# Spreading the first half's layer-2 rows into PSUM by TensorE, with its first contraction ahead of the second pair's sums

## The chip, the cores and the metric

One core of one Trainium2 chip. The metric is the device time of one execution in microseconds, the median of three runs of the same program; lower is better.

## The reference

1024 examples with 32 fields each look up 16-wide rows in 32 tables. Three layers of a compressed interaction network follow, each an einsum over pairs of rows, then a small dense tower.

```
e = jnp.stack([tbl_0[ids[:, 0]], ..., tbl_31[ids[:, 31]]], axis=1)      # (1024, 32, 16)
x0 = xk = e
for W in (W0, W1, W2):                       # (32, 32, 64), (32, 64, 64), (32, 64, 64)
    xk = relu(einsum('bmd,bhd,mhk->bkd', x0, xk, W))
    outs.append(sum(xk, axis=2))             # (1024, 64) per layer
h = concatenate([outs[0], outs[1], outs[2], dense_ctx], axis=1)         # (1024, 208)
h = relu(h @ W_top1 + b_top1); h = relu(h @ W_top2 + b_top2); y = h @ W_top3
```

## The kernel before

**Tiling.** The batch is cut into 16 "pairs" (PAIRS), each of 64 examples times 16 dimensions = 1024 columns (COLS). Layers 1 and 2 multiply each of the 32 rows of x0 with each of the 64 rows of the layer before it. VectorE forms these products into a ring of four tiles `prod` (RING = 4), and TensorE contracts them with the weights into one PSUM bank per layer (`acc[1]`, `acc[2]`). A pair has 8 product steps per layer. VectorE reads two operands: `xrep`, the replicated rows of x0, which SyncE loads from a DRAM scratch, and the replicated rows of the layer before.

**Halves.** The first three pairs (HALVED = 3) are worked in halves c = 0, 1 of 512 columns, four product steps u for each half and layer. In this text (1,p,c,u) stands for step u of half c of pair p in layer 1, and (2,p,c,u) for the same in layer 2. VectorE's `half_products` (L557 to L569 of the profile hold the two multiplications) makes step u and adds one to `prod_ready`; TensorE's `half_contract` (L781) takes it in 16 matmuls and adds one to `prod_used`. A product step waits until the step four before it is used. `first1(p)` is 16p and `first2(p)` is 16p + 8 here, the counts at which a pair's layer begins.

**Where the replicated rows come from.** For layer 1 of the halved pairs TensorE spreads `y[0]` into PSUM (`spread_first`, `spread`, both through `spread_rows`, L756): a matmul with a 0/1 matrix writes each of 32 rows four times, and VectorE reads the products' second operand from PSUM (the rows `prod<-xrep,banks`). For layer 2 the rows of `y[1]` are copied by DMA into `yrep2` in SBUF (`replicate`, L200): two transfers issued by ScalarE in `half_relu1` (s = 0) and two by SyncE in `half_rows2` (s = 1) for each half; semaphore `yrep2_half[c]` counts 64 for a half. VectorE then reads both operands from SBUF (`prod<-xrep,yrep`).

**PSUM.** Eight banks. Before: `acc[0..2]` are banks 0, 1, 2, `mlp` is bank 3, `sums` banks 4 to 7. The very first half's spread rows for layer 1 lie in banks 2 and 3, all others' in banks 4 to 7.

**Layer 0 of the next pair.** GpSimd gathers pair after pair (L229, 16 indirect DMAs each, half a pair per semaphore `gathered[slot][c]`). For each next pair TensorE makes sums of embedding rows (`pair_sums(0, p+1, kk)`, kk = 0, 1; 16 matmuls each, L688), ScalarE squares them (`squares_of`, L387) and TensorE weighs the squares (`layer0`, own squares L718, the rest L707) into `acc[0]`; `relu0` (L415) writes `y[0]`. `pair_sums(.., 0)` waits until the pair is gathered, `pair_sums(.., 1)` until the first two squares are read out of the banks.

**Order of the work.** Each engine's order is written out by hand. For pair 0 TensorE runs: the layer-1 contractions of half 0, then (1,0,1,0) to (1,0,1,3), `pair_sums(0,1,0)`, (2,0,0,0), (2,0,0,1), `pair_sums(0,1,1)`, (2,0,0,2), `layer0` of pair 1, (2,0,0,3), `spread(1)`, (2,0,1,0) to (2,0,1,3), then layer 1 of pair 1. VectorE runs (1,0,0,u), (1,0,1,u) with one row reduction `reduce_d` (L595) between, (2,0,0,u) with the reduction of `y[1]` after u = 2, (2,0,1,u), then pair 1. SyncE's queue at that point: `store_half(1,0)` (x0 of the next pair to the scratch, after its gather), `half_rows2(0,0)`, `store_half(1,1)`, `half_rows2(0,1)`, a wait for `yrep2_half[1]`, then the 16 loads `load_half(1, c)` (L267) of pair 1.

Of the kernel before, what the change touches and what calls it, by code (L numbers as in the profile page):

```python
# [18 lines left out]
CCOLS = GCOLS // 2  # L19
COLS = QUADS * GCOLS  # L20
HALF = COLS // 2
# [3 lines left out]
TS, SS = FIELDS // 4, UNITS // 32  # L25
# [4 lines left out]
HALVED = 3  # L30
# [8 lines left out]
def cin_tower(nc, ids, table, pick, spread, back, w0_ab, w0_diag, w1, w2, dense, wt1, bt1, wt2, bt2, wt3, out):  # L39
# [6 lines left out]
    with ctx:  # L46
# [3 lines left out]
        def sem(name):  # L50
            return ctx.enter_context(nc.semaphore(name))
# [36 lines left out]

        banks = ctx.enter_context(nc.psum_tensor("banks", [P, 8, HALF], F32))
        acc = [banks[:, n, :] for n in range(3)]
        mlp = banks[:, 3, :]
        sums = [banks[:, 4 + q, :] for q in range(QUADS)]

        def rows(p, c):

            if p == 0 and c == 0:
                return banks[:, 2:2 + SS, :].rearrange("p s (g x) -> p s g x", g=2)
            at = 2 * CCOLS * c  # L100
            return banks[:, 4:4 + 2 * SS, at:at + 2 * CCOLS].rearrange("p (s g) x -> p s g x", g=2)

        own_acc = mlp[:, 0:UNITS]
        h1_acc = mlp.rearrange("p (m g) -> p m g", m=MLP1 // P)
# [17 lines left out]
        yrep2_half = [sem(f"yrep2_half{c}") for c in range(2)]  # L122
        spread_step = sem("spread_step")
        spread_done = sem("spread_done")
        pick_in = sem("pick_in")
        spread_in = sem("spread_in")
        w0_in = sem("w0_in")
# [39 lines left out]
        def first2(p):  # L167
            return 16 * p + 8 if isinstance(p, int) and (p < HALVED or p == PAIRS - 1) else 16 * p + 16
# [66 lines left out]
        def _(sp):  # L235
# [34 lines left out]
            def store_half(p, c):  # L270
                sp.wait_ge(gathered[p][c], GATHERED)
                store_chunk(p, c, True)

            def half_rows2(p, c):

                sp.wait_ge(relued[1] if c else relued1_half, p + 1)
                if p >= 2:
                    sp.wait_ge(prod_ready, first2(p - 2) + TS)
                replicate(sp, yrep2[p % 2], y[1], yrep2_half[c], range(SS) if p and c else (1,), c)
# [36 lines left out]
            load_half(0, 0, range(TS - 2, TS))  # L316
            store_half(0, 1)
            load_half(0, 1)
            for c in range(2):
                store_half(1, c)  # L320
                half_rows2(0, c)

            sp.wait_ge(yrep2_half[1], REPLICATED)
            for c in range(2):
# [8 lines left out]

            load_xrep(3, 0, 1, lambda t: first2(1) + TS, range(0, 2))
            half_rows2(2, 0)
            sp.wait_ge(yrep2_half[0], REPLICATED * 3)
            load_xrep(3, 0, 1, lambda t: first2(1) + TS, range(2, 5))
            half_rows2(2, 1)
            sp.wait_ge(yrep2_half[1], REPLICATED * 3)
# [36 lines left out]
        def _(act):  # L376
# [50 lines left out]
            def half_relu1(p, c):  # L427
                act.wait_ge(prod_used, first1(p) + TS // 2 * (c + 1))
                if p:
                    act.wait_ge(reduced[1], p)  # L430
                    act.wait_ge(yrep2_half[c], REPLICATED * p)
                at = 2 * CCOLS * c
                nc.scalar.activation(y[1][:, at:at + 2 * CCOLS], acc[1][:, at:at + 2 * CCOLS],
                                     ACT.Relu).then_inc(relued[1] if c else relued1_half, 1)
                if p and c:
                    return
                act.wait_ge(relued[1] if c else relued1_half, p + 1)
                if p >= 2:
                    act.wait_ge(prod_ready, first2(p - 2) + TS)
                replicate(act, yrep2[p % 2], y[1], yrep2_half[c], (0,), c)  # L440

            def relu1(i, n):
                p, _, _, par, half = pair(i, n)
                act.wait_ge(prod_used, first1(p) + TS)
                act.wait_ge(reduced[1], p)
                if isinstance(p, int) and p == HALVED:
                    for c in range(2):
                        act.wait_ge(yrep2_half[c], REPLICATED * p)
                else:
                    act.wait_ge(yrep2_in[1 - par], REPLICATED * (half - 1))  # L450
                nc.scalar.activation(y[1][:], acc[1][:], ACT.Relu).then_inc(relued[1], 1)  # L451
                act.wait_ge(relued[1], p + 1)

                act.wait_ge(prod_ready, first2(p - 2) + TS)
                replicate(act, yrep2[par], y[1], yrep2_in[par])
# [97 lines left out]
        def _(dve):  # L553
# [6 lines left out]
            def half_products(at, u, c, xr, rows_of_half):  # L560

                if not (isinstance(at, int) and at + u < RING):
                    dve.wait_ge(prod_used, at + u - RING + 1)
                x_u = xr[:, 2 * u:2 * u + 2, HALF * c:HALF * c + HALF]
                width = 2 * CCOLS
                tiles = bass.AP(x_u.tensor, x_u.offset, [x_u.ap[0], [COLS, 2], [0, SS], [width, 2], [1, width]])
                rows_u = bass.AP(rows_of_half.tensor, rows_of_half.offset,
                                 [rows_of_half.ap[0], [0, 2], *rows_of_half.ap[1:]])
                nc.vector.tensor_tensor(prod[u][:].rearrange("p t (s g x) -> p t s g x", s=2, g=2), tiles, rows_u,  # L569
                                        ALU.mult).then_inc(prod_ready, 1)  # L570
# [12 lines left out]
                        reduce_d(m, of)  # L583

            def half_layer2(p, c, between):
                dve.wait_ge(yrep2_half[c], REPLICATED * (p + 1))
                for u in range(TS // 2):
                    half_products(first2(p) + TS // 2 * c, u, c, xrep[p % 2],
                                  yrep2[p % 2][:, :, HALF * c:HALF * c + HALF].rearrange("p s (g x) -> p s g x", g=2))
                    for m, of in between.get(u, ()):  # L590
                        reduce_d(m, of)

# [38 lines left out]
            for p in range(HALVED):  # L631
                half_layer1(p, 0, {1: ((0, p),)} if p else {})
                half_layer1(p, 1, {0: ((2, 0),)} if p == 1 else {} if p else {1: ((0, 0),)})
                half_layer2(p, 0, {} if p + 1 == HALVED else {2: ((1, p),)})
                half_layer2(p, 1, {})
            reduce_d(2, 1)
            layer1(0, 3, {1: ((1, 2),), 3: ((0, 3),), 5: ((2, 2),)})
            layer1(0, 4, {1: ((1, 3),), 5: ((0, 4),)})
# [34 lines left out]
        def _(pe):  # L673
# [76 lines left out]
                    mm = weigh(k, c)  # L750
                mm.then_inc(layer0_done if c else layer0_half, 1)

            def spread_rows(s, g, to, cols):

                at = UNITS * g + 32 * s
                return nc.tensor.matmul(to, spread_sb[at:at + 32, :], y[0][at:at + 32, cols], start=True, stop=True)  # L756

            def spread_first():

                pe.wait_ge(relued0_half, 1)  # L760
                for g in range(2):
                    for s in range(SS):
                        mm = spread_rows(s, g, rows(0, 0)[:, s, g, :], slice(0, 2 * CCOLS))
                    mm.then_inc(spread_done if g else spread_step, 1)
                    if g == 0:
                        pe.wait_ge(spread_step, 1)

            def spread(p, some=range(2)):
                pe.wait_ge(relued[0], p + 1)
# [27 lines left out]
            def half_layer2(p, c, u):  # L797
                if u == 0 and c == 0 and p:
                    pe.wait_ge(relued[2], p)
                half_contract(first2(p) + TS // 2 * c, u, w2_sb, acc[2], c)  # L800
# [125 lines left out]
            spread(0, (1,))  # L926
            half_layer1(0, 0, 2)
            half_layer1(0, 0, 3)
            for p in range(HALVED):
                for c in range(0 if p else 1, 2):  # L930
                    for u in range(TS // 2 - c):
                        half_layer1(p, c, u)
                if p:

                    pe.wait_ge(prod_ready, first1(p) + TS)
                    pair_sums(0, p + 1, 0)
                half_layer1(p, 1, TS // 2 - 1)
                if p == 0:
                    pair_sums(0, 1, 0)
                if p + 1 < HALVED:  # L940
                    half_layer2(p, 0, 0)
                    if p == 0:
                        half_layer2(p, 0, 1)
                    pair_sums(0, p + 1, 1)
                    if p:
                        half_layer2(p, 0, 1)
                    half_layer2(p, 0, 2)
                    for k in range(SUMS + 1):
                        layer0(0, p + 1, k)
                    half_layer2(p, 0, 3)  # L950
                    spread(p + 1)
                    for u in range(TS // 2):
                        half_layer2(p, 1, u)
                else:

                    pair_sums(0, p + 1, 1)
                    half_layer2(p, 0, 0)
                    for k in range(SUMS + 1):
                        layer0(0, p + 1, k)
                    for u in range(1, TS // 2):  # L960
                        half_layer2(p, 0, u)
                    half_layer2(p, 1, 0)
                    pair_sums(0, p + 2, 0)
                    for u in range(1, TS // 2):
                        half_layer2(p, 1, u)
# [80 lines left out]
```

## Time and profile before

| | |
|---|---|
| three runs | 639.87, 640.06, 646.93 us; median 640.06 |
| the profiled execution, its own time | 639.04 us |
| its span in the trace | 637.2 us (1.84 us lie around it) |
| busy: TensorE matmul, VectorE, GpSimd, ScalarE | 97%, 94%, 70%, 18% |
| mean granted TensorE clock | 0.997 |

Times in the trace are counted from the span's start. Busy shares are of the span; an engine's idle time costs only where that engine is the one that the rest waits for. In the rows, the first number is the start, the second the length of the stretch from its first start to its last end, xN the count of instructions in it, and the square brackets tell how long the engine sat idle before it and what it waited for. PE is TensorE, DVE VectorE, ACT ScalarE, POOL GpSimd, SP SyncE; SPq and ACTq are DMA issues by SyncE and ScalarE.

### The profile page before, as it was taken

Reading aid. Unit: us, or ns where it says so; the run is one execution under the profiler, and the core shown is the slowest. Engines: PE = TensorE matmul, PEld = TensorE weight load, DVE = VectorE, ACT = ScalarE, POOL = GpSimd, SP = SyncE. Lnnn points to the kernel's source line nnn. Section 1 sums busy time; section 2 is a strip of 40 time slices with the busy share of each in tenths; the row PEclk is TensorE's granted clock in tenths of the full one; section 3 lists DMA queues with packets and bytes.
Section 4 is the critical chain, followed back from the end, with each engine's and each line's share of the span. In section 5 each row is a group of like instructions: output and inputs, shape, how many; then the busy total and the mean of one; then the engine's idle time right before and its main releaser. Section 6 shows DMA issues by size and latency. Waiting matters only on the chain.

```text
span 637.2 us, 9658 instructions
## 1 busy us (share of the span) xinstructions
PE 615.2 (97%) x3785; PEld 262.2 (41%) x3788; DVE 596.6 (94%) x316; ACT 114.3 (18%) x193; POOL 448.4 (70%) x262
## 2 busy tenths in 40 slices
PE   7879999999999999999999999999999999999998
PEld 3445655554334333443334333343334333343443
DVE  1597999979999999999999999999999999999995
ACT  0302020221201203121121302122030310210101
POOL 5778788788888888888888888888888882000000
PEclk9999999999999999999999999999999999999999
DMA  6667247679438093653809266380936639092200
GB/s 194 166 170 239 66 95 261 211 203 319 99 93 319 13 311 99 206 207 89 321 12 337 73 182 234 78 331 9 288 127 198 214 84 318 14 318 83 69 13 0
DMA packets 60883, 106.18 MB, mean 167 GB/s; under 512 B 16049, under 2 KB 28193, under 8 KB 60850
## 3 DMA queue, kind: packets, MB, share of 16 engines
q1 hardware_dynamic: 34946, 73.48, 32.7%
q10 hardware_dynamic: 17712, 30.13, 16.2%
q0 software_dynamic: 8192, 2.11, 3.7%
q8 instruction: 23, 0.38, 0.3%
q14 instruction: 10, 0.08, 0.0%
HBM read 72.42 MB, written 2.10 MB: 117 GB/s over the span
## 4 chain that ended last, share of the span: by engine, by line
PE 65%; DVE 12%; issue 11%; ACTq 5%; POOL 2%; DMA 2%; ACT 1%; SPq 1%; DVEq 0%
PE banks L808 38%; DVE prod L557 8%; PE banks L781 8%; PE banks L707 7%; PE banks L688 5%; ACTq L200 4%; DVE prod L569 3%; POOL emb L229 2%; PE banks L827 2%; PE banks L718 2%; DVE zt L595 1%; PE banks L819 1%; DMA xrep<-x_scratch 1%; SPq L267 1%; PE banks L834 1%
## 5 line engine op out<-in xcount | busy, mean ns | idle before, releaser
L229 POOL DMA_INDIRECT emb<-in_table,rows_sb x256 | 447.4, 1748 | 78.0 <-issue 77.1
L557 DVE TENSOR_TENSOR prod<-xrep,yrep 128x2048 f32<-128x2048 f32 x207 | 460.0, 2288 | 3.8 <-DMA yrep<-y 2.0
L808 PE MATMUL banks<-prod,w_sb 128*64 128x512 f32 x1664 | 377.7, 595 | 5.4 <-DVE prod L557 3.9
L808 PEld LDWEIGHTS banks<-prod,w_sb 128*64 128x64 f32 x1664 | 115.0, 137 | 230.6 <-issue 199.2
L781 PE MATMUL banks<-prod,w_sb 128*64 128x256 f32 x768 | 88.3, 384 | 3.7 <-DVE prod L569 1.7
L387 ACT ACTIVATE squares<-banks 128x1024 f32<-128x1024 f32 x60 | 58.2, 1023 | 76.7 <-PE banks L688 76.7
L781 PEld LDWEIGHTS banks<-prod,w_sb 128*64 128x64 f32 x768 | 54.0, 138 | 37.6 <-issue 8.5
L569 DVE TENSOR_TENSOR prod<-xrep,banks 128x2048 f32<-128x2048 f32 x24 | 53.5, 2282 | 11.5 <-DMA xrep<-x_scratch 9.8
L707 PE MATMUL banks<-squares,w_sb 128*64 128x512 f32 (+1 forms) x272 | 63.6, 569 | 0.2 <-ACT squares L397 0.2
L569 DVE TENSOR_TENSOR prod<-xrep,yrep 128x2048 f32<-128x2048 f32 x24 | 53.6, 2287 | 5.2 <-PE banks L781 3.7
L688 PE MATMUL banks<-emb,pick_sb 32*128 32x256 f32 (+1 forms) x544 | 37.7, 394 | 3.9 <-issue 2.5
L688 PEld LDWEIGHTS banks<-emb,pick_sb 32*128 32x128 f32 x544 | 24.3, 188 | 26.6 <-issue 23.0
L707 PEld LDWEIGHTS banks<-squares,w_sb 128*64 128x64 f32 x272 | 19.1, 137 | 34.3 <-issue 29.1
L595 DVE TENSOR_REDUCE zt<-y 128x512 f32 (+1 forms) x47 | 32.0, 681 | 0.0
L415 ACT ACTIVATE y<-banks 128x512 f32<-128x512 f32 x15 | 9.0, 599 | 121.4 <-PE banks L707 121.4
L461 ACT ACTIVATE y<-banks 128x512 f32<-128x512 f32 x15 | 9.0, 599 | 87.6 <-PE banks L808 65.8
L451 ACT ACTIVATE y<-banks 128x512 f32<-128x512 f32 x13 | 7.8, 597 | 73.1 <-PE banks L808 43.1
L718 PE MATMUL banks<-own,w_own 128*64 128x256 f32 (+1 forms) x136 | 17.3, 375 | 0.0
L679 PE MATMUL banks<-pick_sb 128*128 128x512 bf16 x38 | 11.8, 470 | 4.2 <-DMA pick_sb<-in_pick 4.0
L827 PEld LDWEIGHTS banks<-h,wt_sb 128*128 128x128 f32 x112 | 13.0, 191 | 6.7 <-ACT h L467 4.2
L819 PEld LDWEIGHTS banks<-feat,wt_sb 128*128 128x128 f32 (+1 forms) x112 | 13.0, 190 | 5.7 <-issue 5.7
L827 PE MATMUL banks<-h,wt_sb 128*128 128x128 f32 x112 | 14.4, 281 | 0.7 <-ACT h L467 0.5
(49 smaller groups left out, 94.9 us busy)
## 6 DMA issues: line engine op xcount, KB each, us to landing
xrep<-x_scratch SPq DMA_DIRECT2D x112, 512.0 KB, 7.1
yrep<-y ACTq DMA_DIRECT2D x102, 256.0 KB, 7.7
xrep<-x_scratch SPq DMA_DIRECT2D x32, 256.0 KB, 4.3
emb<-in_table,rows_sb POOLq DMA_INDIRECT x256
yrep<-y SPq DMA_DIRECT2D x16, 128.0 KB, 2.7
x_scratch<-emb SPq DMA_DIRECT2D x52, 32.0 KB
w_sb<-in_w ACTq DMA_DIRECT2D x2, 512.0 KB, 6.0
yrep<-y ACTq DMA_DIRECT2D x8, 128.0 KB, 2.6
```

The lines of the kernel that those rows point to most:

```text
L200: engine.dma_start(dst[:, s, to:to + width], bass.AP(src.tensor, src.offset + (UNITS * g + 32 * s) * pitch + at, [[pitch, 32], [0, 4], [1, ...
L229: nc.gpsimd.indirect_dma_start(emb[slot][:, j * DIM:j * DIM + DIM], None, table, bass.IndirectOffsetOnAxis(ap=rows_sb[:, JS * p + j:JS * p ...
L387: nc.scalar.activation(squares[:, 2 * kk + k, :].rearrange("p (q x) -> p q x", q=QUADS), banks[:, 4:4 + QUADS, GCOLS * k:GCOLS * k + GCOLS ...
L557: nc.vector.tensor_tensor(prod[t % RING][:], xr[:, t:t + 1, :].to_broadcast([P, SS, COLS]), yr[:], ALU.mult).then_inc(prod_ready, 1)
L569: nc.vector.tensor_tensor(prod[u][:].rearrange("p t (s g x) -> p t s g x", s=2, g=2), tiles, rows_u, ALU.mult).then_inc(prod_ready, 1)
L595: nc.vector.tensor_reduce(zt[:, n, bass.ds(p, 1), :].rearrange("u o r -> u (o r)"), y[n][:].rearrange("p (r d) -> p r d", d=DIM), AXX, ALU ...
L688: return nc.tensor.matmul(sums[q][:, at:at + cols.stop - cols.start], pick_sb[FIELDS * q:FIELDS * q + FIELDS, P * k:P * k + P], emb[slot][ ...
L707: mm = nc.tensor.matmul(acc[0][UNITS * g:UNITS * g + UNITS, at:at + width], w0_sb[:, k, :], squares[:, k, HALF * g + at:HALF * g + at + wi ...
L718: nc.tensor.matmul(to, w0_own[:, q, :], of, start=(q % 2 == 0), stop=False)
L781: mm = nc.tensor.matmul(to[UNITS * g:UNITS * g + UNITS, 2 * CCOLS * c:2 * CCOLS * c + 2 * CCOLS], w[:, 2 * u + t, s, :], prod[u][:, t, HAL ...
L808: mm = nc.tensor.matmul(to[UNITS * c:UNITS * c + UNITS, :], w[:, t, s, :], prod[t % RING][:, s, HALF * c:HALF * c + HALF], start=(t == 0 a ...
L827: mm = nc.tensor.matmul(h2_acc[:, m, :], wt2_sb[:, k, P * m:P * m + P], h1[:, k, :], start=(k == 0), stop=(k == MLP1 // P - 1))
```

## The change

For the half (p = 0, c = 0) alone, the layer-2 rows come from a new TensorE step `spread_second` (8 matmuls of 256 columns, in two groups with a wait between, writing to banks 1 and 2) instead of the four DMA copies. The PSUM banks are assigned anew so that these two are free: `acc[0..2]` become banks 2, 3, 0, `mlp` bank 1, and the first half's layer-1 rows banks 0 and 1. TensorE runs `spread_second` right after (1,0,0,3). Its order after (1,0,1,3) becomes (2,0,0,0), `pair_sums(0,1,0)`, (2,0,0,1), and on as before. As `acc[0]` (bank 2) now holds rows that VectorE reads, `layer0` of pair 1 waits until VectorE has made (2,0,0,3). VectorE reduces `y[1]` after (2,0,1,0) instead of after (2,0,0,2). SyncE no longer issues `half_rows2(0,0)`, and ScalarE returns from `half_relu1(0,0)` before its two copies; the counts awaited on `yrep2_half[0]` drop by one half.

```
-        acc = [banks[:, n, :] for n in range(3)]
-        mlp = banks[:, 3, :]
+        acc = [banks[:, n, :] for n in (2, 3, 0)]
+        mlp = banks[:, 1, :]
...
-                return banks[:, 2:2 + SS, :].rearrange("p s (g x) -> p s g x", g=2)
+                return banks[:, 0:SS, :].rearrange("p s (g x) -> p s g x", g=2)
...
+        first_rows2 = banks[:, 1:1 + SS, :].rearrange("p s (g x) -> p s g x", g=2)
... SyncE
-            for c in range(2):
-                store_half(1, c)
-                half_rows2(0, c)
+            store_half(1, 0)
+            store_half(1, 1)
+            half_rows2(0, 1)
... ScalarE, half_relu1
-                    act.wait_ge(yrep2_half[c], REPLICATED * p)
+                    if p == 1 and c == 0:
+                        act.wait_ge(spread2_done, 1)
+                    else:
+                        act.wait_ge(yrep2_half[c], REPLICATED * (p if c else p - 1))
...
-                if p and c:
+                if p == c == 0 or p and c:
                     return
... VectorE
             def half_layer2(p, c, between):
-                dve.wait_ge(yrep2_half[c], REPLICATED * (p + 1))
+                if p == c == 0:
+                    dve.wait_ge(spread2_done, 1)
+                    rows2 = first_rows2
+                else:
+                    dve.wait_ge(yrep2_half[c], REPLICATED * (p + 1 if c else p))
...
-                half_layer2(p, 0, {} if p + 1 == HALVED else {2: ((1, p),)})
-                half_layer2(p, 1, {})
+                half_layer2(p, 0, {2: ((1, p),)} if 0 < p < HALVED - 1 else {})
+                half_layer2(p, 1, {} if p else {0: ((1, p),)})
... TensorE
+            def spread_second():
+
+                pe.wait_ge(relued[0], 1)
+                pe.wait_ge(relued1_half, 1)
+                for g in range(2):
+                    for s in range(SS):
+                        mm = spread_rows(s, g, first_rows2[:, s, g, :], slice(0, 2 * CCOLS), 1)
+                    mm.then_inc(spread2_done if g else spread2_step, 1)
+                    if g == 0:
+                        pe.wait_ge(spread2_step, 1)
...
             half_layer1(0, 0, 3)
+            spread_second()
...
-                if p == 0:
-                    pair_sums(0, 1, 0)
                 if p + 1 < HALVED:
                     half_layer2(p, 0, 0)
                     if p == 0:
+                        pair_sums(0, 1, 0)
                         half_layer2(p, 0, 1)
...
                     half_layer2(p, 0, 2)
+                    if p == 0:
+
+                        pe.wait_ge(prod_ready, first2(0) + TS // 2)
                     for k in range(SUMS + 1):
                         layer0(0, p + 1, k)
```

## Rows read from the trace of the kernel before

**Rows 1.** The page's first part: busy time and share of the span by engine.

```profile
PE 615.2 (97%) x3785; PEld 262.2 (41%) x3788; DVE 596.6 (94%) x316; ACT 114.3 (18%) x193; POOL 448.4 (70%) x262
```

**Rows 2.** The chain that ended last, in order of time: start, length, what.

```profile
23.04 3.00 DMA emb<-in_table,rows_sb
...
42.95 1.95 PE banks L781 x16
44.90 2.50 issue
```

**Rows 3.** Timeline of TensorE's matmuls, 37 to 78 us.

```profile
37.45 7.45 PE L781 MATMUL banks<-prod,w_sb 128*64 128x256 f32 x64 [0.48 <-ACT y L433]
47.40 2.08 PE L688 MATMUL banks<-emb,pick_sb 32*128 32x256 f32 x16 [2.50 <-issue]
49.41 4.38 PE L781 MATMUL banks<-prod,w_sb 128*64 128x256 f32 x32
53.72 1.15 PE L688 MATMUL banks<-emb,pick_sb 32*128 32x256 f32 x16
...
56.57 1.03 PE L718 MATMUL banks<-own,w_own 128*64 128x256 f32 x8
...
60.87 1.90 PE L781 MATMUL banks<-prod,w_sb 128*64 128x256 f32 x16
62.70 1.15 PE L756 MATMUL banks<-y,spread_sb 32*128 32x256 f32 x16
63.77 14.03 PE L781 MATMUL banks<-prod,w_sb 128*64 128x256 f32 x128
```

**Rows 4.** Timeline of VectorE, 42 to 71 us.

```profile
42.82 6.69 DVE L569 TENSOR_TENSOR prod<-xrep,yrep 128x2048 f32<-128x2048 f32 x3
...
50.02 9.06 DVE L569 TENSOR_TENSOR prod<-xrep,yrep 128x2048 f32<-128x2048 f32 x4
62.81 2.29 DVE L569 TENSOR_TENSOR prod<-xrep,yrep 128x2048 f32<-128x2048 f32 x1 [3.73 <-PE banks L781]
65.86 4.49 DVE L569 TENSOR_TENSOR prod<-xrep,banks 128x2048 f32<-128x2048 f32 x2 [0.76 <-PE banks L781]
```

**Rows 5.** Windows: stretch, its length, busy us by engine, then clock, DMA share, GB/s.

```profile
20.00:22.00 2.00, 1.75 (x10) 0.91 (x12) 0.00 (x0) 0.00 (x0) 1.39 (x3) 1.00 1.05 278
48.00:50.00 2.00, 2.00 (x20) 1.16 (x14) 2.00 (x2) 0.42 (x1) 1.70 (x2) 0.50 0.52 113
50.00:52.00 2.00, 2.00 (x18) 1.25 (x16) 2.00 (x2) 1.52 (x2) 1.70 (x2) 0.78 0.34 72
...
75.00:100.00 25.00, 23.87 (x210) 13.50 (x206) 25.00 (x14) 5.55 (x8) 20.73 (x15) 1.00 0.46 121
```

**Rows 6.** Timeline of TensorE: the first half's spread for layer 1.

```profile
20.02 1.47 PE L756 MATMUL banks<-y,spread_sb 32*128 32x256 f32 x8 [0.48 <-ACT y L403]
```

**Rows 7.** Timeline of ScalarE, 44 to 52 us.

```profile
44.95 0.39 ACT L433 ACTIVATE y<-banks 128x256 f32<-128x256 f32 x1 [7.55 <-PE banks L781]
...
47.42 0.42 ACT L383 ACTIVATE own<-emb 128x256 f32<-128x256 f32 x1 [2.09 <-DMA emb<-in_table,rows_sb]
49.58 1.94 ACT L387 ACTIVATE squares<-banks 128x1024 f32<-128x1024 f32 x2 [1.74 <-PE banks L688]
```

**Rows 8.** Timeline of GpSimd: pair 1's last two gathers.

```profile
42.35 0.94 POOL L229 DMA_INDIRECT emb<-in_table,rows_sb  x1 [0.30 <-issue]
43.60 2.32 POOL L229 DMA_INDIRECT emb<-in_table,rows_sb  x1 [0.30 <-issue]
```

**Rows 9.** Timeline of SyncE's queue, 47 to 63 us.

```profile
47.94 1.21 SPq L200 DMA_DIRECT2D yrep<-y  x2
51.21 11.36 SPq L267 DMA_DIRECT2D xrep<-x_scratch  x16
```

**Rows 10.** Views by tile: time to landing of the yrep copies, then of the xrep loads.

```profile
DMA to landing us min/median/max: 2.6/2.6/2.8
...
DMA to landing us min/median/max: 2.9/4.4/9.9
```

More of the change, by code:

```diff
@@ L124, in cin_tower @@
         spread_done = sem("spread_done")
+        spread2_step = sem("spread2_step")
+        spread2_done = sem("spread2_done")
         pick_in = sem("pick_in")
@@ L335, in _ @@
             half_rows2(2, 0)
-            sp.wait_ge(yrep2_half[0], REPLICATED * 3)
+            sp.wait_ge(yrep2_half[0], REPLICATED * 2)
             load_xrep(3, 0, 1, lambda t: first2(1) + TS, range(2, 5))
@@ L447, in relu1 @@
                     for c in range(2):
-                        act.wait_ge(yrep2_half[c], REPLICATED * p)
+                        act.wait_ge(yrep2_half[c], REPLICATED * (p if c else p - 1))
                 else:
@@ L585, in half_layer2 @@
             def half_layer2(p, c, between):
-                dve.wait_ge(yrep2_half[c], REPLICATED * (p + 1))
+                if p == c == 0:
[3 more added lines that the diff above has]
+                    dve.wait_ge(yrep2_half[c], REPLICATED * (p + 1 if c else p))
+                    rows2 = yrep2[p % 2][:, :, HALF * c:HALF * c + HALF].rearrange("p s (g x) -> p s g x", g=2)
                 for u in range(TS // 2):
-                    half_products(first2(p) + TS // 2 * c, u, c, xrep[p % 2],
-                                  yrep2[p % 2][:, :, HALF * c:HALF * c + HALF].rearrange("p s (g x) -> p s g x", g=2))
+                    half_products(first2(p) + TS // 2 * c, u, c, xrep[p % 2], rows2)
                     for m, of in between.get(u, ()):
@@ L751, in first_layer0, with spread_rows @@
                 mm.then_inc(layer0_done if c else layer0_half, 1)
-            def spread_rows(s, g, to, cols):
+            def spread_rows(s, g, to, cols, n=0):
                 at = UNITS * g + 32 * s
-                return nc.tensor.matmul(to, spread_sb[at:at + 32, :], y[0][at:at + 32, cols], start=True, stop=True)
+                return nc.tensor.matmul(to, spread_sb[at:at + 32, :], y[n][at:at + 32, cols], start=True, stop=True)
             def spread_first():
```

## The prediction, made before the changed kernel ran

> **What bounds the kernel now.** I read four views in this order: the page, the chain that ended last, the timelines of each engine around the edit, and the windows with the granted clock. The page says that TensorE is busy for 97% of the span and VectorE for 94% [rows 1]. With two engines this full, a gain is only real if both of them move earlier, and a shift that both take is carried to the end, since neither has idle time to give away.
>
> The chain shows where TensorE isn't full: after (1,0,1,3), which ends at 44.90, it idles 2.50 us [rows 2]. Its next work is `pair_sums(0,1,0)` at 47.40 [rows 3], and ScalarE's first read of the same pair begins at 47.42 on the gather's arrival [rows 7], so the wait is for the gather. The windows add a second loss: the granted clock is 0.50 in 48 to 50 us (the level of 1.2 GHz) and 0.78 on average in 50 to 52, after the engine had stood still, where it is 1.00 (2.4 GHz) elsewhere [rows 5]. From 47.40 to 77.80 TensorE has no gap [rows 3]. VectorE runs ahead of it, fills the ring of four and stops twice: 3.73 us before (2,0,1,3) at 62.81 and 0.76 us before (1,1,0,0) at 65.86 [rows 4]. After that VectorE is the full engine (25.00 us of 75 to 100 [rows 5]). So the edit is worth what it takes from the start of (1,1,0,0) at 65.86, and that start hangs on TensorE.
>
> **The change part by part: TensorE replayed.** Unit prices from full-clock rows: eight contractions take 14.03 us, 1.75 each [rows 3]; 16 matmuls of pair sums 1.08 (53.72 to 56.57 holds them and one contraction, 2.85 - 1.77) [rows 3]; `layer0` 4.30, from 56.57 to 60.87 [rows 3]; `spread(1)` 1.07, from 62.70 to 63.77 [rows 3].
>
> The new `spread_second` has no row, but its twin has: 8 matmuls of the same form in the same two groups with a wait between took 1.47 us [rows 6]. Bounds: below, half of the 16-matmul spread, 0.54 [rows 3]; above, 1.47 with a second start wait of 0.48 [rows 6], 1.95. I take 1.47, the same form. It begins at 37.45, where (1,0,1,0) begins now, since both wait for the same relu [rows 3].
>
> - 37.45 to 38.92: `spread_second`.
> - 38.92 to 45.92: (1,0,1,0) to (1,0,1,3), 4 x 1.75. Before, these took 7.45 because the last one had to wait for its product and began at 42.95 [rows 2, 3]; now that product is there first. So the spread costs 1.02 net, not 1.47.
> - 45.92 to 47.67: (2,0,0,0). Its product starts at 42.82 and is done by 45.1 [rows 4]. This is the work that fills the old idle stretch.
> - 47.67 to 48.75: `pair_sums(0,1,0)`. The gather landed at 47.40 already [rows 7], so there is nothing to wait for, with 0.27 us to spare even if it gets no faster.
> - 48.75 to 50.50: (2,0,0,1), product done by 47.3 [rows 4].
> - `pair_sums(0,1,1)` needs the first two squares: ScalarE starts about 0.15 after the sums, and takes 1.94 [rows 7], so it begins at 50.9, a small new wait of 0.4, and ends at 51.97.
> - 51.97 to 53.72: (2,0,0,2).
> - `layer0` of pair 1 now waits for VectorE's fourth product. VectorE does three products and one reduction in 7.20 us (42.82 to 50.02), hence 2.20 a product and 0.60 a reduction [rows 4]. As the reduction is moved out from between, the fourth ends at 42.82 + 8.8 + 0.1 = 51.7. Behind this wait stands all of TensorE's queue; it is met 2.0 us before TensorE arrives. 53.72 to 58.02.
> - 58.02 to 59.8: (2,0,0,3), before 60.87 to 62.77.
>
> The sum of terms: idle 2.50 gone; the low clock gone, 0.93 on the pair sums (2.01 against 1.08, start to start) and 0.81 on the two contractions (4.31 against 3.50) [rows 3]; spread 1.02 net; wait for squares 0.4. 2.50 + 1.74 - 1.02 - 0.4 = 2.8 us.
>
> **VectorE replayed.** Its start of (2,0,0,0) stays 42.82: it has no idle time before that, and the spread rows are ready at 38.92. (2,0,1,0) starts at 51.6. It reads the copies of half 1. Relu of half 1 ends 1.0 us later than before (46.36 against 45.34 [rows 7]); ScalarE's two copies follow it; SyncE's two began at 47.94 and let the loads start at 51.21 [rows 9], so the copies landed then. That would be 0.4 us in time even unchanged. Then (2,0,1,0), the moved reduction, (2,0,1,1), (2,0,1,2) until 58.9, and (2,0,1,3) waits for the ring until 59.9: 1.0 us idle instead of 3.73. (1,1,0,0) waits for `spread(1)` (to 60.9) and a contraction of 1.95, thus starts at 62.9 instead of 65.86. The loads of pair 1's x0 begin at 51.21 at the latest and land 4.4 us after issue as a median [rows 9, 10], so the first are in place.
>
> **What is removed at no price.** Four copies of 128 KB: ScalarE and SyncE wait for TensorE's next step and for gathers there, and VectorE's row at 42.82 has no idle time before it, so it never waited for them [rows 4]. Costed at nothing, they would cost only if (2,0,0,0) had waited. VectorE reading from PSUM instead of SBUF: one product with both operands in SBUF took 2.29 (62.81); two with one operand in PSUM took 4.49 (65.86), which is 2.20 from start to start and 2.29 for the last [rows 4]; the same, so nothing.
>
> **The gathers.** The last gather of pair 1 lasts 2.32 us, the one before it 0.94 [rows 8]; between them VectorE goes over to products with both operands in SBUF (42.82) [rows 4]. If that is the cause, this gather now takes 0.94; a gather at 23.04 landed 3.00 after its start [rows 2], which gives 46.6 instead of 47.4, and copies and loads 0.7 us earlier. The bounds are nothing and 0.8 us of margin; the sum doesn't use it.
>
> The Trainium skill, "SBUF — State Buffer", "Who interferes with whom", says that a VectorE instruction with two SBUF inputs contends with a GpSimd instruction that reads SBUF. By it the gathers during (2,0,0,u) become short, by a reading that blames the queues they stay long; the sum is 2.8 either way, but by the rule the margin before `pair_sums(0,1,0)` is 1.1 us instead of 0.3, and I hold a wait there for less likely.
>
> **Sum.** The span goes from 637.2 to 634.4, the profiled execution's own time from 639.04 to 636.2. The median of the runs shown is 640.06, 1.0 above that execution; by the same 2.8 it becomes 637.3, my forecast, a gain of 0.4%. A measurement of this kernel tells about 2% from no change, so this will count as the same.
>
> **The rivals.**
> *The clock falls elsewhere.* TensorE now pauses twice near 37 to 39 us (0.48 before the spread, about the same within). If it comes back at the lower level, an episode like the present one costs 1.74, and the time is 640.06 - 1.1 = 639.0. Against it: the twin with the same two pauses ran at 1.00 [rows 5, 6]. Beside that, the Trainium skill, "TensorE: Matmul & The Clock Gate", "A second HAM failure mode: psum-queue depth-cycling", tells of a kernel whose small pauses between groups of matmuls kept taking its clock down; by it the sum would be 1.1, by the twin's row 2.8.
>
> *The gain is given back later.* The shift of 2.8 may be eaten by something that doesn't move with the two engines, such as the gathers of pairs 2 to 4, which run on GpSimd's own pace. That gives 640.1. Against it: GpSimd is 70% busy [rows 1] and gets faster, if anything.
>
> *More is gained.* VectorE's two stops add up to 4.49 [rows 4]. If the spread hides wholly and the squares come sooner, all of it goes: 635.6.
>
> *Slower: the copies of half 1 come late.* VectorE needs them at 51.6, can lose 1.0 before TensorE notices, and at 55.4 the whole gain is gone. The xrep loads took up to 9.9 us to land [rows 10]; a copy issued by SyncE at 47.9 that took as long would land at 57.8, and the kernel would be 2.4 slower than before, 642.5. Against it: the yrep copies themselves took 2.8 at most [rows 10], and pair 1's loads are issued only after these copies [rows 9].
>
> **How the numbers follow.** Forecast 0.62, clock 0.13, given back 0.14, more 0.06, slower 0.05. The forecast's own range is 636.3 to 638.3 (spread 0.54 to 1.95, squares' wait 0 to 0.4, run to run some tenths). The range 635.4 to 640.8 takes in all but the slower case and leaves room for medians that differ by some tenths; I hold it for 0.85. None of the cases reaches 12.8 us: faster 0.01, same 0.98, slower 0.01.
>
> **What would show it.** Right: TensorE without a gap from 37.45 on beyond 0.5 us, clock 1.00 in 46 to 52, (2,0,0,0) at 46, (2,0,0,3) done near 59.8, VectorE's stop before (2,0,1,3) near 1.0 us, (1,1,0,0) near 62.9, gathers of 0.94 until 51.6, and a span of 634.4. Wrong: a clock below 1.00 in 38 to 52, a VectorE wait for a DMA at 51.6, a TensorE wait for VectorE before `layer0`, or (1,1,0,0) at 62.9 and yet a span near 637.

## The result, and the profile after

In 22 executions of each kernel the changed one took 638.64 us in the median (637.05 to 641.55), the one before 643.93 (639.56 to 650.17): ratio 0.993, 95% interval 0.9909 to 0.995. Two repetitions, each beside new executions of the kernel before, gave 637.47 against 638.58 (0.9968, 0.9936 to 1.0000) and 637.47 against 639.66 (0.9967, 0.9933 to 1.0001). By 2% that is the same. The median lies 1.3 us above the forecast of 637.3, inside the range of 635.4 to 640.8 and 0.3 outside the narrower one of 636.3 to 638.3. That it is so near is partly luck: the forecast starts from the 640.06 of three executions, where 22 give 643.93, and takes off 2.8 us, where this comparison shows 5.3; the two errors partly cancel. (The ratios leave out executions more than 1.5% above a kernel's fastest; medians and counts here are of all.) More telling than the medians is where the executions lie: above 642 us there are 15 of 22 of the kernel before and none of 22 of the changed one; in the two repetitions 10 of 35 and 10 of 29 against none of 12 and none of 12.

The profiled execution after took 637.19 us, its span 635.1 against 637.2. TensorE's timeline around the edit:

```profile
37.20 1.46 PE L769 MATMUL banks<-y,spread_sb 32*128 32x256 f32 x8 [0.58 <-ACT y L441]
38.59 7.13 PE L805 MATMUL banks<-prod,w_sb 128*64 128x256 f32 x64
45.97 1.95 PE L805 MATMUL banks<-prod,w_sb 128*64 128x256 f32 x16 [0.24 <-DVE prod L578]
47.84 1.15 PE L701 MATMUL banks<-emb,pick_sb 32*128 32x256 f32 x16
48.92 1.95 PE L805 MATMUL banks<-prod,w_sb 128*64 128x256 f32 x16
51.12 1.15 PE L701 MATMUL banks<-emb,pick_sb 32*128 32x256 f32 x16 [0.26 <-issue]
52.20 1.95 PE L805 MATMUL banks<-prod,w_sb 128*64 128x256 f32 x16
53.98 1.03 PE L731 MATMUL banks<-own,w_own 128*64 128x256 f32 x8
...
58.28 1.90 PE L805 MATMUL banks<-prod,w_sb 128*64 128x256 f32 x16
```

Against [rows 3]: the spread took 1.46, the idle 2.50 and the long sums (2.08) are gone, and (2,0,0,3) starts at 58.28 instead of 60.87. The granted clock of the windows agrees; it was 0.50 in 48 to 50 us [rows 5]:

```profile
46.00:48.00 2.00, 2.00 (x20) 1.18 (x24) 2.00 (x1) 0.53 (x2) 1.66 (x2) 1.00 0.25 42
48.00:50.00 2.00, 2.00 (x26) 1.34 (x28) 2.00 (x2) 0.91 (x2) 1.39 (x3) 1.00 0.94 211
```

VectorE and GpSimd (start, length) after:

```profile
39.24 13.27 DVE L578 TENSOR_TENSOR prod<-xrep,banks 128x2048 f32<-128x2048 f32 x6
52.42 2.29 DVE L578 TENSOR_TENSOR prod<-xrep,yrep 128x2048 f32<-128x2048 f32 x1
...
60.22 2.29 DVE L578 TENSOR_TENSOR prod<-xrep,yrep 128x2048 f32<-128x2048 f32 x1 [0.52 <-PE banks L805]
63.27 4.49 DVE L578 TENSOR_TENSOR prod<-xrep,banks 128x2048 f32<-128x2048 f32 x2 [0.76 <-issue]
```

```profile
43.54 0.94 POOL L234 DMA_INDIRECT emb<-in_table,rows_sb  x1 [0.31 <-issue]
...
52.28 0.94 POOL L234 DMA_INDIRECT emb<-in_table,rows_sb  x1 [0.30 <-issue]
53.53 1.99 POOL L234 DMA_INDIRECT emb<-in_table,rows_sb  x1 [0.30 <-issue]
```

(1,1,0,0) starts at 63.27 against 65.86 [rows 4], 2.6 earlier. And the gathers stay at 0.94 until 52.28 and lengthen in the first one after VectorE took up products with two SBUF operands at 52.42. Of the 2.6 the end kept 2.1: at a tower step at 195.33 TensorE waited 0.88 us for ScalarE, which had taken 5.63 us to issue four copies just before, against 4.61 in the kernel before.

### The profile page after: what moved, and what is told of

It reads as the page before. It is cut to its first block, busy times and chain, and to the rows that moved or that the text cites. A ratio compares the mean times of both kernels' runs of the same rounds, so it can differ in the third digit from the quotient of the medians.

```text
span 635.1 us, 9671 instructions
## 1 busy us (share of the span) xinstructions
PE 613.9 (97%) x3793; PEld 261.2 (41%) x3796; DVE 596.7 (94%) x316; ACT 114.2 (18%) x193; POOL 446.4 (70%) x262
## 4 chain that ended last, share of the span: by engine, by line
PE 73%; DVE 9%; issue 8%; ACTq 3%; POOL 2%; DMA 2%; ACT 1%; SPq 1%; DVEq 0%
PE banks L832 45%; PE banks L720 8%; PE banks L805 8%; PE banks L701 5%; DVE prod L566 4%; DVE prod L578 3%; ACTq L205 3%; PE banks L731 2%; POOL emb L234 2%; PE banks L851 2%; PE banks L843 2%; DVE zt L608 1%; DMA xrep<-x_scratch 1%; SPq L272 1%; PE banks L858 1%
## 5 line engine op out<-in xcount | busy, mean ns | idle before, releaser
L566 DVE TENSOR_TENSOR prod<-xrep,yrep 128x2048 f32<-128x2048 f32 x207 | 460.1, 2285 | 4.2 <-DMA yrep<-y 2.0
L578 DVE TENSOR_TENSOR prod<-xrep,banks 128x2048 f32<-128x2048 f32 x28 | 62.3, 2281 | 11.8 <-DMA xrep<-x_scratch 10.7
L578 DVE TENSOR_TENSOR prod<-xrep,yrep 128x2048 f32<-128x2048 f32 x20 | 44.8, 2287 | 1.8 <-PE banks L805 1.6
```

The lines of the kernel that those rows point to most:

```text
L566: nc.vector.tensor_tensor(prod[t % RING][:], xr[:, t:t + 1, :].to_broadcast([P, SS, COLS]), yr[:], ALU.mult).then_inc(prod_ready, 1)
```

## The experiments

**First set: which part does it?** Each against the same 35 executions of the kernel before (638.58 median, 635.58 to 645.2, 10 above 642).

*e1_reorder_only*, the new order without the spread:

```
-                if p == 0:
-                    pair_sums(0, 1, 0)
                 if p + 1 < HALVED:
                     half_layer2(p, 0, 0)
                     if p == 0:
+                        pair_sums(0, 1, 0)
                         half_layer2(p, 0, 1)
```

> The kernel before, with (2,0,0,0) moved ahead of pair_sums(0,1,0) and nothing else: the rows still come by DMA. The replay says: (1,0,1,3) ends at 44.9, (2,0,0,0) fills 45.2 to 47.0, the gather (still long, landing near 47.4) costs a wait of 0.4, and without the spread's 1.0 on TensorE everything after is about 3.1 us earlier: (1,1,0,0) at 62.7 instead of 65.86, clock 1.00 in 46 to 52, time 3.1 below the kernel before and 0.3 below the changed one. Rival, the spread makes the gain (rows in PSUM, short gathers): under 1 us gained here, (1,1,0,0) near 65.

Measured 639.32 (637.28 to 649.38), ratio 0.9994 (0.9965 to 1.0024). The start went nearly as expected, (1,1,0,0) at 63.27 instead of 62.7, exactly where the changed kernel has it. Yet the profiled span is 641.9, 6.8 us more than the changed kernel's from the same milestone. That execution, of 643.74, is one of the two of 12 above 642. GpSimd's, then TensorE's timeline of e1 near 240 us show where it goes:

```profile
234.47 2.49 POOL L229 DMA_INDIRECT emb<-in_table,rows_sb  x1 [0.30 <-issue]
```

```profile
238.40 1.94 PE L808 MATMUL banks<-prod,w_sb 128*64 128x512 f32 x8 [0.27 <-DVE prod L557]
241.85 1.15 PE L688 MATMUL banks<-emb,pick_sb 32*128 32x256 f32 x16 [1.51 <-DMA emb<-in_table,rows_sb]
...
317.79 1.15 PE L688 MATMUL banks<-emb,pick_sb 32*128 32x256 f32 x16 [1.42 <-DMA emb<-in_table,rows_sb]
```

TensorE waits for the gather of pair 7, and again for 9, 11, 13 and 15 (1.51, 1.42, 1.18, 1.30, 1.13, together 6.5 us; the profile names no releaser for the last two). In the changed kernel the same gather started at 227.31 and its sums at 240.30, 13.0 later, with no wait:

```profile
227.31 2.48 POOL L234 DMA_INDIRECT emb<-in_table,rows_sb  x1 [0.30 <-issue]
```

In e1 there were only 7.4 us between them, 1.51 of them waited. So both theories of this run failed in part: the early gain was there, and the time wasn't. The waits explain the profiled execution and not the median: the ten executions at or below 642 have a median of 639.2, no lower than those of the kernel before (638.05).

*e2_spread_only*, the changed kernel with the old order:

```
+                if p == 0:
+                    pair_sums(0, 1, 0)
                 if p + 1 < HALVED:
                     half_layer2(p, 0, 0)
                     if p == 0:
-                        pair_sums(0, 1, 0)
                         half_layer2(p, 0, 1)
```

> The changed kernel with TensorE's old order, pair_sums(0,1,0) ahead of (2,0,0,0). If the gather lands at 45.8 as in the changed kernel's trace, TensorE reaches the sums at 45.7 and hardly waits: clock 1.00, and a gain of 2.5 to 2.9 us, the same as the whole change, (1,1,0,0) near 63.2. Then either part alone removes the idle time, the order by filling it, the spread by shortening the gathers and by taking TensorE's time. Rival, the order makes the gain: a wait of 1 us or more stays before the sums, and under 1 us is gained.

Measured 636.97 (635.88 to 640.14), ratio 0.9977 (0.9952 to 1.0001), none of 12 above 642, (1,1,0,0) at 62.73 and no wait before the sums. In TensorE's timeline, the sums at 45.90 follow the contraction at once:

```profile
44.02 1.95 PE L805 MATMUL banks<-prod,w_sb 128*64 128x256 f32 x16 [0.24 <-DVE prod L578]
45.90 1.15 PE L701 MATMUL banks<-emb,pick_sb 32*128 32x256 f32 x16
46.98 3.67 PE L805 MATMUL banks<-prod,w_sb 128*64 128x256 f32 x32
```

The spread alone does all that the change does.

*e3_warm_gap*, the kernel before with warm matmuls in the idle stretch:

```
                 if p == 0:
+                    for _ in range(9):
+                        nc.tensor.matmul(mlp, ones[:, 0:P], ones[:, 0:HALF], start=True, stop=True)
                     pair_sums(0, 1, 0)
```

> The kernel before with nine warm-up matmuls of 512 bf16 columns in the idle time ahead of pair_sums(0,1,0), results unused. The wait for the gather stays, the clock should not fall. If the low clock costs what the rows say (0.93 + 0.81), the sums take 1.15 instead of 2.08, (1,1,0,0) starts 1.7 earlier, at 64.1, and the time is 1.7 lower. Rival, the clock's fall costs nothing in the end because VectorE is the limit: (1,1,0,0) stays at 65.9 and so does the time.

Measured 639.97 (637.68 to 641.13), ratio 0.9988 (0.9957 to 1.0019), (1,1,0,0) at 64.73, clock 1.00. The milestone is 1.1 earlier than in the first trace, but the median isn't better. In this trace the last gather of pair 1 was a short one, so there was no wait left to keep the clock up in: the experiment can't price the clock. None of its 12 lay above 642; the extra matmuls held TensorE for 1.8 us (46.08 to 47.90), which is time that GpSimd gained on it (the table below has this trace), but that this is the reason wasn't tested.

*e4_after_again*, the changed kernel as it is.

> The changed kernel again, on this chip and against the same runs of the kernel before as its parts. The replay gives 2.8 us of gain in the median (0.996); the first comparison gave 0.993. If the kernel before scatters more because its wait for the gather and its clock differ from run to run, the lowest runs differ by 2 to 3 us and the medians by more.

Measured 637.47 (636.30 to 639.53), ratio 0.9968 (0.9936 to 1.0000). The lowest execution of the kernel before, 635.58, lies under its lowest, so the part on lowest executions failed, and the medians differ by 1.1, less than the replay's 2.8. The gain isn't a shift that every execution has.

**Second set: is it GpSimd's lead?** The kernel before: 638.80 in 29 executions, 636.12 to 648.69, 8 above 642.

*e5_spread_more*, a longer spread:

```
             def spread_second():
...
                 pe.wait_ge(relued1_half, 1)
+                for _ in range(4):
+                    for s in range(SS):
+                        spread_rows(s, 0, first_rows2[:, s, 0, :], slice(0, 2 * CCOLS), 1)
```

> The changed kernel with 16 more spread matmuls (the first group's, five times instead of once) ahead of the real ones, about 1.1 to 1.7 us more on TensorE at 37 us. If TensorE's path from 37 us on sets the start of (1,1,0,0), that moves by the same 1.1 to 1.7 from 63.3 (or 62.8) and the time with it. Rival, there was room (TensorE would have waited for the gather or for products anyway): less than 0.5 us.

The stretch took 3.19 us instead of 1.46, and (1,1,0,0) started at 64.53, 1.0 to 1.8 later than in the three traces of the changed kernel (63.27, 62.78 and, below, 63.57). Time 638.27 (637.52 to 641.77), ratio 0.9987 (0.9949 to 1.0025), 0.8 above e4, though on another chip and within the scatter. The replay of TensorE's path holds; that the time follows it isn't shown by this.

*e6_after_gathers_late* and *e7_before_gathers_late*: six additions on GpSimd between the gathers of pairs 1 and 2, in the changed kernel and in the one before.

```
+                if p == 2:
+                    for k in range(6):
+                        nc.gpsimd.tensor_tensor(idle_sb[:, JS:], ids_sb[:, 1 + JS:],
+                                                ids_sb[:, 0:1].to_broadcast([P, BATCH // QUADS - JS]),
+                                                ALU.add).then_inc(idle_step, 1)
+                        pool.wait_ge(idle_step, k + 1)
```

> The changed kernel with six additions on GpSimd between the gathers of pairs 1 and 2, about 5 us in which it gathers nothing; nothing near 45 us depends on them. In the slow execution of e1, with the order alone, GpSimd's gathers ran 5 us later than in the others and TensorE waited for them at every second pair to the end. Theory: GpSimd's lead is what the kernel before lacks in some executions and the spread gives, so taking 5 us of it away brings waits for gathers of pairs 7, 9, 11, ... and executions of 640 to 645 us. Rival, the lead doesn't matter: 636 to 640 as the changed kernel has, and no wait of TensorE for a gather after 60 us.

> The kernel before with the same six additions on GpSimd. Theory of the lead: it is nearer to its limit than the changed one, so nearly all of its executions now wait for gathers, median 643 or more, against 638.6 of the kernel before. Rival: the median stays within 1 us of the kernel before.

e6: 638.93 (636.96 to 657.13), ratio 1.0006 (0.9963 to 1.0049), 3 of 12 above 645: with 4 us of its lead taken, the changed kernel has executions up there again, of which its 46 unmodified ones (22, 12 and 12) had none. But the median lies in the rival's 636 to 640, and the profiled execution, of 638.99, is one without waits; the three slow ones weren't traced. e7: 658.50 (650.53 to 665.07), ratio 1.0246 (1.0161 to 1.0331). But the doses weren't equal, as GpSimd's timelines of e6 and of e7 show:

```profile
44.38 3.88 POOL L231 TENSOR_TENSOR idle_sb<-ids_sb 128x240 int32<-128x240 int32 x6
```

```profile
44.40 15.71 POOL L226 TENSOR_TENSOR idle_sb<-ids_sb 128x240 int32<-128x240 int32 x6
```

0.65 us for each while VectorE reads one operand from PSUM, 2.6 while it reads both from SBUF. e7 alone proves little.

*e8_before_again*, the kernel before as a kernel of its own.

> The kernel before, unchanged, for a second trace and for the size of a difference that is none: the ratio should hold 1.000 in its interval. Theory of the lead: if its profiled execution is one of the slow ones (above 641), its trace has TensorE waiting for gathers of later pairs; if it is one of the fast ones, it has no such wait.

Measured 638.03 (636.98 to 647.05), 5 of 12 above 642, ratio 0.9986 (0.9943 to 1.0028): so a difference of 0.1% or even 0.4% between two medians is none here. Its trace, of an execution of 637.15, is the second trace of the kernel before, and has no wait for a gather, as the theory wanted of a fast one (VectorE, GpSimd, TensorE):

```profile
44.56 6.69 DVE L569 TENSOR_TENSOR prod<-xrep,yrep 128x2048 f32<-128x2048 f32 x3
...
63.41 4.48 DVE L569 TENSOR_TENSOR prod<-xrep,banks 128x2048 f32<-128x2048 f32 x2 [0.55 <-PE banks L781]
```

```profile
43.83 0.94 POOL L229 DMA_INDIRECT emb<-in_table,rows_sb  x1 [0.30 <-issue]
45.08 2.59 POOL L229 DMA_INDIRECT emb<-in_table,rows_sb  x1 [0.30 <-issue]
```

```profile
44.70 1.95 PE L781 MATMUL banks<-prod,w_sb 128*64 128x256 f32 x16 [0.25 <-DVE prod L569]
46.58 1.15 PE L688 MATMUL banks<-emb,pick_sb 32*128 32x256 f32 x16
47.66 3.67 PE L781 MATMUL banks<-prod,w_sb 128*64 128x256 f32 x32
```

Here VectorE starts (2,0,0,0) at 44.56 instead of 42.82, just after the last gather of pair 1 had begun. It had stood still for 3.13 us before 35.18; the loads of x0 issued before that landed 5.0 us after issue as a median, 4.1 in the first trace, and are the likely reason. That gather took 0.94 instead of 2.32 [rows 8], TensorE didn't idle before the sums, their length is the full clock's, and (1,1,0,0) starts at 63.41, as in the changed kernel. The idle 2.50 and the low clock, on which the prediction's sum stands, are a matter of a microsecond between two engines, and there are executions without them. Seven traces have these rows by DMA. Where VectorE's first product from SBUF began before that gather (first trace, e1, e9) the gather took 2.32, 3.02 and 2.82; where the gather began first (e3, e7, e8, e10) it took 0.94.

**Third set: the same dose, and the opposite one.** The kernel before: 639.66 in 29 executions, 636.39 to 647.63, 10 above 642.

*e9_before_less_lead*: as e7 with two additions.

```
-                    for k in range(6):
+                    for k in range(2):
```

> The kernel before with two of the additions on GpSimd instead of six. In e7 six took 15.7 us while VectorE read both operands from SBUF, in e6 only 3.9 while it read PSUM, so e7 took four times the lead that e6 did; two should take about 5 us, the dose of e6. Theory of the lead: the changed kernel with this dose had 3 of 12 executions above 645; the kernel before, which already has 5 of 12 to 9 of 29 above 642, should have most of them there, median 643 or more, and its trace should show TensorE waiting for gathers of every second pair. Rival, only e7's large dose hurts: median within 1 us of the kernel before.

All six executions lie above 642: 648.70 (643.65 to 656.93), ratio 1.0119 (1.0059 to 1.018). Two additions took 4.40 us. TensorE waits for the gathers of pairs 7, 9, 11, 13, 15 (2.17, 1.14, 1.47, 1.21, 1.45). The first of them in its timeline:

```profile
245.12 1.15 PE L696 MATMUL banks<-emb,pick_sb 32*128 32x256 f32 x16 [2.17 <-DMA emb<-in_table,rows_sb]
```

*e10_before_more_lead*: the last eight gathers of pair 2 become plain copies, in the kernel before. It leaves out the lookup of these rows: they are fixed rows of the table, so its output is not the reference's.

```
                 for j in range(JS):
+                    if p == 2 and j >= 8:
+                        nc.gpsimd.dma_start(emb[slot][:, j * DIM:j * DIM + DIM],
+                                            table[P * j:P * j + P, :]).then_inc(gathered[slot][1], 16)
+                        continue
```

> The kernel before with the last eight gathers of pair 2 replaced by plain copies of table rows on the same GpSimd queue (pair 2's second half then has other rows; all counts stay). If such a copy costs GpSimd less than a gather's 1.25 to 2.2 us, GpSimd gains lead after pair 1 and nothing before 60 us changes. Theory of the lead: no execution above 642, median near 637.5, as the changed kernel has. Rival, the slow executions come from the start (the wait before pair_sums(0,1,0), its clock): a quarter to a half of them stay above 642.

The eight copies took 4.34 us in GpSimd's timeline, half of the 8 x 1.25 that gathers of 0.94 need at best:

```profile
63.04 4.34 POOL L230 DMA_DIRECT2D emb<-in_table  x8
```

Measured 637.48 (635.85 to 641.35), ratio 0.9951 (0.9919 to 0.9983), none of 12 above 642. With nothing changed before 60 us and 5 us or more of lead given after it, the kernel before takes the changed kernel's time.

*e11_after_third* and *e12_spread_only_again*, repetitions of e4 and e2 beside them.

> The changed kernel once more, beside e9, e10 and e12 on one chip. Theory: median 637 to 638.5, none above 642, lowest executions no lower than the lowest of the kernel before. Rival (the gain is the shift of 2.6 us in each execution): its lowest lies 2 us under the lowest of the kernel before.

> The changed kernel in TensorE's old order, again, now beside the changed kernel on the same chip. If the spread does the work and the order adds only its wait for the squares (0.26 us), it lies 0 to 0.6 us under the changed kernel, with as few slow executions. Rival, the order helps as well: above it.

e11: 637.47 (636.43 to 641.40), ratio 0.9967 (0.9933 to 1.0001); its lowest is no lower than the 636.39 of the kernel before, as the theory said. e12: 637.85 (635.80 to 640.07), ratio 0.9976 (0.9947 to 1.0005). e2 lay 0.5 below the changed kernel on one chip, e12 0.4 above on another: the order of the two steps makes no difference that can be told. No version here is known to beat the changed kernel.

## Why the prediction was right, and where it wasn't

**The replay of TensorE held.** Spread 1.46 (predicted 1.47), (2,0,0,0) at 45.97 (45.92), the wait for squares 0.26 (0.4), clock 1.00 throughout, (2,0,0,3) from 58.28 (58.02), (1,1,0,0) at 63.27 (62.9). VectorE's stop was 0.52 instead of 1.0, since VectorE itself was 0.8 later at the start ((2,0,1,0) at 52.42 instead of 51.6). The spread's net price of 1.02 wasn't seen: e1 has no spread and reaches (2,0,0,3) at the same 58.28, as it waits for products instead. `layer0`'s new wait cost nothing, and (2,0,1,0) at 52.42 didn't wait for its copies.

**The step that failed is the sum of terms: "idle 2.50 gone; the low clock gone, 0.93 on the pair sums ... and 0.81 on the two contractions".** They were taken from one execution as though every one had them. e8 is an execution of the kernel before without either. e1 has the same early shift as the changed kernel and no lower time. The median's gain, 5.3, 1.1 and 2.2 us in three comparisons, comes at least in large part from elsewhere.

**What stands in its place is a term that was costed at nothing.** Under "The gathers" the prediction saw that one of them would get shorter and wrote "the sum doesn't use it"; under the rival of a gain given back, that GpSimd "gets faster, if anything". If the executions above 642 are those that wait for gathers, as argued below, this is the larger part of the effect on the mean: the means fell by 5.1, 2.0 and 2.5 us in the three comparisons, and the executions above 642 make up 3.5, 1.6 and 2.0 of it. While VectorE multiplies from SBUF, a gather takes 1.90 with 0.30 before it, 2.20, just what a product takes [rows 4], so GpSimd makes one gather a product and sixteen a pair. GpSimd's timeline of the kernel before, first gathers of pairs 8 and 10:

```profile
231.92 1.90 POOL L229 DMA_INDIRECT emb<-in_table,rows_sb  x1 [0.30 <-issue]
...
306.37 1.90 POOL L229 DMA_INDIRECT emb<-in_table,rows_sb  x1 [0.30 <-issue]
```

That is 74.45 us for two pairs; VectorE's own period, by its waits, is the same:

```profile
225.71 2.29 DVE L557 TENSOR_TENSOR prod<-xrep,yrep 128x2048 f32<-128x2048 f32 x1 [0.28 <-PE banks L808]
...
300.16 2.29 DVE L557 TENSOR_TENSOR prod<-xrep,yrep 128x2048 f32<-128x2048 f32 x1 [0.28 <-PE banks L808]
```

GpSimd therefore wins back no time in the steady part: the lead with which it enters is kept to the end. The lead is here the time from the start of a pair's last gather to the start of its sums, with what TensorE waited. Where it is too small, TensorE waits 1.1 to 2.2 us at every second pair, 6.5 us in all in e1 and 7.4 in e9. The traces, by their timelines of GpSimd and TensorE, in us:

| trace | lead at pair 2 | at pair 7 | at pair 15 | waits for gathers, pair 7 on |
|---|---|---|---|---|
| kernel before, first; e8 | 12.3; 9.6 | 13.0; 8.0 | 13.1; 8.1 | none |
| e3, e10 | 11.1, 14.9 | 10.2, 17.6 | 10.3, 18.0 | none |
| e1, e9 | 8.6, 8.6 | 7.4, 8.0 | 7.1, 7.4 | five each |
| e7 | 2.5 | 6.5 | 10.3 | one, 3.43 |
| changed kernel, e4, e11 | 13.6, 12.3, 13.6 | 13.0, 13.0, 15.6 | 13.1, 13.1, 15.7 | none |
| e2, e12 | 13.4, 13.5 | 15.6, 15.6 | 15.7, 15.7 | none |
| e5, e6 | 14.8, 9.8 | 17.8, 10.2 | 18.2, 10.3 | none |

The first traces of both kernels have the same 13.0, so the two pages gave no sign of this. But e8, the other trace of the kernel before, is at the limit (its lines are GpSimd's last gather of pair 7, ScalarE's first read of that pair and TensorE's sums):

```profile
231.76 1.90 POOL L229 DMA_INDIRECT emb<-in_table,rows_sb  x1 [0.30 <-issue]
239.63 0.42 ACT L383 ACTIVATE own<-emb 128x256 f32<-128x256 f32 x1 [1.35 <-DMA emb<-in_table,rows_sb]
239.77 1.15 PE L688 MATMUL banks<-emb,pick_sb 32*128 32x256 f32 x16
```

The gather lets ScalarE go 0.14 us before the sums start. The table also shows what e1 lost: in the first trace TensorE's own loss of 2.6 us at the start is time that GpSimd gains on it (12.3 at pair 2); e1 takes that loss away, keeps the long gather and enters with 8.6.

Why a wait doesn't cure itself shows in e1, on VectorE and GpSimd, about 50 us after TensorE's wait of 1.51:

```profile
292.17 2.29 DVE L557 TENSOR_TENSOR prod<-xrep,yrep 128x2048 f32<-128x2048 f32 x1 [0.28 <-PE banks L808]
```

```profile
293.01 2.27 POOL L229 DMA_INDIRECT emb<-in_table,rows_sb  x1 [0.30 <-issue]
```

VectorE stops five times for the full ring between 289 and 302 us, 1.52 us in all, where it stops once, for 0.28, in the first trace of the kernel before; the five gathers beside these stops take 2.27 to 2.39 instead of 1.90. By these rows TensorE's wait is handed on to VectorE and by it to GpSimd, and the lead is as short as before two pairs later. Only in e7, after a wait of 3.43, did it grow (to 10.2).
The change puts four of VectorE's products onto PSUM operands, and the gathers during 9 us cost 1.25 instead of 2.20 each. The Trainium skill, "SBUF — State Buffer", "Who interferes with whom", says that a VectorE instruction with two SBUF inputs contends with a GpSimd instruction that reads SBUF; the traces agree (0.94 against 1.99 in the changed kernel, 0.65 against 2.6 for e6's and e7's additions). The prediction cited this rule for a margin of 0.8 us before one step and put no term for it into the sum.

How far this is shown: lead taken from the kernel before puts all executions above 642 (e9), lead given to it leaves none there (e10), lead taken from the changed kernel brings some back (e6), the spread without the order has none (e2, e12), and the two traces with waits at every second pair are those with the smallest lead at pair 2 but for e7. Not shown: a trace of an unmodified execution of the kernel before above 642; that those have the same waits is argued from e1 and e9. The executions at or below 642 differ too, 638.05 against 637.48 and 638.59 against 637.47 in the medians; that the idle time and the clock of some executions make up this part fits, but wasn't tested.

**The rivals.** The clock stayed at 1.00 from 36 to 66 us, through the pauses around the spread. Copies of half 1 landed 2.8 to 4.0 us after issue in e6 and 3.2 to 3.8 in e11, instead of 2.6 in the first trace, and in e5 VectorE waited 1.29 for them, so this rival had more to it than its 0.05, but the margin held in the changed kernel. "Given back later" is close to what e1 did, by waits for gathers as named, yet not in the changed kernel.

## What to carry to other kernels

An engine at 70% busy whose instructions stretch to the length of another engine's can't catch up: ask for its lead where the steady part begins, not for its busy share. One trace is one execution: before summing the idle time that an edit removes, ask by what margin it arose, and take a second trace if that is under a microsecond. Time that a busy engine loses is lead for the one that feeds it: an edit that removes only the loss can spend the lead. A few products with an operand in PSUM gave GpSimd time here for one spread of 1.46 on TensorE.

## What the runs showed of the hardware that wasn't expected

A plain integer addition on GpSimd took 0.65 us beside products with one PSUM operand and 2.6 beside products with two SBUF operands, four times as long; a gather only doubled, from 0.94 to 1.90. Plain copies on GpSimd's queue cost 0.54 us each (4.34 for eight), about half of a short gather with the pause before it.
